# Cross-attention, two layers: GpSimd's subtraction for batch 0 moved from the head to behind that for batch 2

## The chip, the cores and the metric

One NeuronCore of one Trainium2 chip runs the whole kernel. The metric is the device time of one execution in microseconds (us): the median of several runs. All inputs and outputs are 32-bit floats.

## The reference, cut to what matters

Eight batches of 256 queries of width 128 attend to 512 context rows of width 64, twice. The first layer takes the softmax over the queries (axis 1), adds the input and normalises; the second takes it over the context rows and adds its own input.

```python
q = x @ Wq + bq;  k = ctx @ Wk + bk;  v = ctx @ Wv + bv
w = softmax(q @ k.T * scale, axis=queries)
y = layernorm(w @ v + x) * gamma + beta          # first layer
Q = y @ Wq1 + bq1;  K = ctx @ Wk1 + bk1;  V = ctx @ Wv1 + bv1
out = y + (softmax(Q @ K.T * scale, axis=context) @ V) @ Wo + bo
```

## The kernel before, in words

The products with the key weights are folded: instead of q and k, one product per batch and layer makes g = W^T x (97 rows: 64, a bias row, gap and a second bias row), and the scores are context times g. In the first layer this is the g product (line 403, `mm_g0`) and the score products (`mm_s0`, lines 444 and 445); in the second lines 465, 480 and 481 (`mm_g1`, `mm_s1`).

Score products run in a faster rounded 32-bit form (fp32r), so each operand is split into a rounded high part and a low remainder. For the context of batch b there are three pieces in SBUF: the rounded high part once in `cT_h1` (VectorE's cast, line 898, `round_cT_h1`), once more in the upper half of `cT_hl` (a cast by VectorE, line 894, or by ScalarE, line 700, `round_cT_hl`), and the low part in the lower half of `cT_hl`: GpSimd's subtraction of `cT_h1` from the context as loaded (line 281, `low_cT`). For batches 6 and 7 a DMA from GpSimd's queue makes the rounded parts (lines 328 and 332). For g, ScalarE rounds (line 644, `round_g0`), VectorE makes the low part (line 794, `low_g0`) and ScalarE repeats the high one (line 704, `repeat_g0`).

Batches 0 and 1 are an exception in the first layer: their scores (lines 419 and 425) are full 32-bit products of the context as loaded, and need none of the three pieces. Their pieces are first read by the second layer's score products (`mm_s1`, lines 480 and 481). Batch 2 is the first whose first layer needs them.

After the scores, VectorE takes the maximum (lines 807 and 814), ScalarE the exponential with its sum (lines 652, 654 and 661), VectorE the reciprocal of the sum (line 821), GpSimd divides the context by it (line 290, `divide_ctx`, two halves a batch), TensorE multiplies (line 546, `mm_rT`), VectorE copies the result out of PSUM (line 904, `copy_rT`), and TensorE applies the value weights (line 558, `mm_y`). VectorE adds the input, takes mean and variance (lines 829 and 832), GpSimd turns the variance into 1/std (lines 300 to 306, `invert_std`), and the second layer follows.

Every engine has its own order of steps, written out by hand in a loop over i in which each step takes batch i plus or minus some lag; engines meet at semaphores that count. Each engine takes its instructions strictly in this order, so a waiting one holds all behind it. On GpSimd's queue two subtractions stand ahead of the loop, and in round i come: the first division of batch i, the inverse of batch i - 2, the second division of batch i, the subtraction for batch i + 2. TensorE's score product of batch b waits for `cT_ready` to count b + 1 subtractions (line 433), and for g, the casts and free space. VectorE's rounds hold, in this order among others: copy of a result, cast of `cT_hl` for batch 3, maximum, reciprocal, low part of g, maximum, and the cast of `cT_h1` for batch i + 1 (up to batch 5).

SyncE's queue holds the loads and stores, all issued from one list. The functions that the change touches, and what calls them:

Of the kernel before, what the change touches and what calls it, by code (L numbers as in the profile page):

```python
# [62 lines left out]
def build(nc, xT, xr, ctxT, ctx, packA, packB, wv0, residual, out):  # L63
    es = ExitStack()
    with es:
# [127 lines left out]
        cT_ready = sem("cT_ready")  # L193
# [78 lines left out]
        @block.gpsimd  # L272
        def _(pool):
            def low_cT(b):

                if b < EARLY:
                    pool.wait_ge(cT_r1, b + 1)
                else:
                    pool.wait_ge(cT_h1_cast[load_of(b)], 16)
                pool.wait_ge(cT_in[load_of(b)], 16)  # L280
                pool.tensor_tensor(cT_hl[0:L, b], ctxT_sb[0:L, b * M:(b + 1) * M], cT_h1[0:L, b].bitcast(F32), ALU.subtract).then_inc(cT_ready, 1)  # L281

            def divide_ctx(b, h):

                pool.wait_ge(rz0_ready[h], b + 1)
                if b >= 2:
                    pool.wait_ge(rT_mm[h], b - 1)
                pool.wait_ge(c_in[load_of(b)], 16)
                tiles = slice(2 * h, 2 * h + 2)
                pool.tensor_tensor(ctxz[:, b % 2, tiles], ctx_sb[:, b, tiles],  # L290
                                   rz0[:, b % 2, tiles, None].to_broadcast([P, 2, LA]), ALU.mult).then_inc(ctxz_ready[h], 1)

            def invert_std(b):

                i = b % 2
                pool.wait_ge(mv_ready, NT * (b + 1))
                if b >= 2:
                    for n in range(NT):
                        pool.wait_ge(yn_ready[n], b - 1)
                pool.tensor_scalar(var_eps[:, i], mv[:, i, :, 1], EPS, 1.0, ALU.add, ALU.mult).then_inc(vareps_ready, 1)  # L300
                pool.tensor_scalar(nmean[:, i], mv[:, i, :, 0], -1.0, 0.0, ALU.mult, ALU.add).then_inc(nmean_ready, 1)
                pool.wait_ge(vareps_ready, b + 1)
                pool.tensor_tensor(rstd[:, i], var_eps[:, i], halves[:, :], ALU.pow).then_inc(rstd_ready, 1)  # L303
                pool.wait_ge(nmean_ready, b + 1)
                pool.wait_ge(rstd_ready, b + 1)
                pool.tensor_tensor(shift[:, i], nmean[:, i], rstd[:, i], ALU.mult).then_inc(shift_ready, 1)

            def residual1(b):

                i = b % 2  # L310
                if b == 0:
                    pool.wait_ge(prep_dve, ADDED)
                for n in range(NT):
                    pool.wait_ge(yn_ready[n], b + 1)
                pool.tensor_tensor(x1g[:, i], yn[:, i], gamma_bc[:, None, :].to_broadcast([P, NT, E]), ALU.mult).then_inc(x1g_ready, 1)  # L315
                pool.wait_ge(x1g_ready, b + 1)
                if b >= 2:
                    pool.wait_ge(o_ready, b - 1)
                pool.tensor_tensor(x1b[:, i], x1g[:, i], bias_bc[:, None, :].to_broadcast([P, NT, E]), ALU.add).then_inc(x1b_ready, 1)  # L319

            def if_batch(step, b, *half):
                if 0 <= b < B:
                    step(b, *half)


            def cast_cT_h1(n):
                lo, hi = LOADS[n]
                pool.dma_start(cT_h1[0:L, lo:hi], ctxT[:, lo * M:hi * M].rearrange("l (b m) -> l b m", m=M)).then_inc(cT_h1_cast[n], 16)

            def cast_cT_hl(n):  # L330
                lo, hi = LOADS[n]
                pool.dma_start(cT_hl[L:2 * L, lo:hi], ctxT[:, lo * M:hi * M].rearrange("l (b m) -> l b m", m=M)).then_inc(cT_hl_cast[n], 16)

            pool.memset(ident[:, :], 0.0).then_inc(ident_ready, 1)
            pool.wait_ge(ident_ready, 1)
            pool.affine_select(out=ident[:, :], in_=ident[:, :], compare_op=ALU.not_equal, fill=1.0, base=0,
                               pattern=[[-1, P]], channel_multiplier=1).then_inc(ident_ready, 1)
            pool.memset(halves[:, :], -0.5).then_inc(consts_ready, 1)
            pool.wait_ge(consts_ready, 1)
            pool.memset(cT_h1[L:R, 3:8].bitcast(F32), 1.0).then_inc(bias_rows_late, 1)  # L340
            pool.memset(cT_h1[L:R, 0:1].bitcast(F32), 1.0).then_inc(bias_rows_late, 1)
            pool.wait_ge(bias_rows_late, 2)
            pool.wait_ge(cT_r, 2)
            low_cT(0)
            low_cT(1)
            for i in range(0, B + 5):
                if_batch(divide_ctx, i, 0)
                if_batch(invert_std, i - 2)
                if_batch(divide_ctx, i, 1)
                if_batch(low_cT, i + 2)  # L350
                if_batch(residual1, i - 4)
                if i == 1:
                    pool.wait_ge(res_in, 16)
                    pool.tensor_tensor(shift_bc[:, :], res_sb[:, 1], res_sb[:, 2], ALU.add).then_inc(shift_bc_ready, 1)
                if i == 2:
                    cast_cT_h1(6)
                if i == 3:
                    cast_cT_hl(6)

        @block.tensor  # L360
        def _(pe):
# [45 lines left out]
            def mm_s0(b, h):  # L407

                if b == 2:
                    pe.wait_ge(w0_ready[0], 1)  # L410
                    pe.wait_ge(w0_ready[1], 1)
                if b >= 3:
                    pe.wait_ge(w0_ready[h], b)
                if b == 0:
                    pe.wait_ge(g0_f_ready, b + 1)
                    pe.wait_ge(cT_in[load_of(b)], 16)
                    pe.wait_ge(bias_rows, 1)
                    for c, done in ((2 * h, s0_first[h]), (2 * h + 1, s0_mm[h])):
                        t.matmul(s0_chunk(0, c), ctxT_sb[:, c * P:(c + 1) * P], g0_f[:, 0], start=True, stop=True).then_inc(done, 1)
                    return  # L420
                if b == 1:
                    pe.wait_ge(g0_f_ready, 2)
                    pe.wait_ge(cT_in[1], 16)
                    for c in range(2 * h, 2 * h + 2):
                        last = t.matmul(s0_chunk(1, c), ctxT_sb[:, M + c * P:M + (c + 1) * P], g0_f[:, 1], start=True, stop=True)
                    last.then_inc(s0_mm[h], 1)
                    return
                pe.wait_ge(g0_ready, b + 1 - FP)
                if b == 2:
                    pe.wait_ge(bias_rows, 2)  # L430
                if b == 3:
                    pe.wait_ge(bias_rows_late, 2)
                pe.wait_ge(cT_ready, b + 1)
                if b == 3:
                    pe.wait_ge(cT_r, 3)
                elif b < EARLY:
                    pe.wait_ge(cT_ra, 1 if b == 2 else b - 2)
                if b < EARLY:
                    pe.wait_ge(cT_r1, b + 1)
                else:  # L440
                    pe.wait_ge(cT_hl_cast[load_of(b)], 16)
                    pe.wait_ge(cT_h1_cast[load_of(b)], 16)
                for c in range(2 * h, 2 * h + 2):
                    t.matmul(s0_chunk(b, c), cT_hl[:, b, c * P:(c + 1) * P], g0_hh[:, b % 2], start=True, stop=False)  # L444
                    last = t.matmul(s0_chunk(b, c), cT_h1[:, b, c * P:(c + 1) * P], g0_lq[:, b % 2], start=False, stop=True)  # L445
                last.then_inc(s0_mm[h], 1)
# [20 lines left out]
            def mm_s1(b, n):  # L467
                pe.wait_ge(g1_ready, b + 1)
                if b == 0:
                    pe.wait_ge(prep_dve, PREPARED)  # L470
                if b == 0 and n == 0:
                    pe.wait_ge(prep_act, 3)
                    pe.wait_ge(prep_dve, ADDED)
                if b < FP:
                    pe.wait_ge(cT_ready, b + 1)
                    pe.wait_ge(cT_r, b + 1)
                    pe.wait_ge(cT_r1, b + 1)
                if b >= 1:
                    pe.wait_ge(w1_ready[n], b)
                t.matmul(S1[:, n], g1_hh[:, b % 2, n * P:(n + 1) * P], cT_hl[:, b], start=True, stop=False)  # L480
                t.matmul(S1[:, n], g1_lq[:, b % 2, n * P:(n + 1) * P], cT_h1[:, b], start=False, stop=True).then_inc(s1_mm[n], 1)  # L481
# [535 lines left out]
```

## Time and profile before

| what | value |
|---|---|
| median of 3 runs | 76.89 us (76.77 to 77.15) |
| the profiled execution, its own time | 76.75 us |
| span of the profiled execution, first to last instruction | 74.9 us |
| TensorE busy | 69.9 us (93%) |
| VectorE busy | 62.4 us (83%) |
| ScalarE busy | 53.9 us (72%) |
| GpSimd busy | 43.4 us (58%) |
| granted TensorE clock | 1.000 |

The profile is of one execution; its times count from the start of the span. In a row, PE is TensorE (PEld its weight loads), DVE VectorE, ACT ScalarE, POOL GpSimd; L281 is line 281. A timeline row gives start, duration, engine, line, operation, tile written and tiles read, shapes and count; a bracket at its end is idle time of the engine just before it, with what the profile infers to have ended it. A row with xN merges N neighbours. An instruction may be shown to start up to about 0.1 us before the one ahead of it on its engine ends. The chain of waits is followed back from the last instruction, at each step to what released it.

### The profile page before, as it was taken

Reading aid. Unit: us, or ns where it says so; the run is one execution under the profiler, and the core shown is the slowest. Engines: PE = TensorE matmul, PEld = TensorE weight load, DVE = VectorE, ACT = ScalarE, POOL = GpSimd, SP = SyncE. Lnnn points to the kernel's source line nnn. Section 1 sums busy time; section 2 is a strip of 40 time slices with the busy share of each in tenths; the row PEclk is TensorE's granted clock in tenths of the full one; section 3 lists DMA queues with packets and bytes.
Section 4 is the critical chain, followed back from the end, with each engine's and each line's share of the span. In section 5 each row is a group of like instructions: output and inputs, shape, how many; then the busy total and the mean of one; then the engine's idle time right before and its main releaser. Section 6 shows DMA issues by size and latency. Waiting matters only on the chain.

```text
span 74.9 us, 1727 instructions
## 1 busy us (share of the span) xinstructions
PE 69.9 (93%) x435; PEld 51.8 (69%) x435; DVE 62.4 (83%) x182; ACT 53.9 (72%) x158; POOL 43.4 (58%) x84
## 2 busy tenths in 40 slices
PE   5999997999999999869999999999999899999960
PEld 4857855889777796567589758947858458486940
DVE  3668999897999999999959997877879988896640
ACT  2425997897999999959986893872575894939420
POOL 5923976599969589669852726624631970611200
PEclk9999999999999999999999999999999999999999
DMA  0887799999950310000000110020020020200222
GB/s 5 248 236 193 194 323 282 246 353 196 326 150 9 107 33 4 0 0 0 9 0 0 34 36 0 0 74 0 9 70 0 0 74 0 69 1 0 79 70 70
DMA packets 6455, 6.55 MB, mean 88 GB/s; under 512 B 685, under 2 KB 5358, under 8 KB 6446
## 3 DMA queue, kind: packets, MB, share of 16 engines
q1 hardware_dynamic: 6062, 5.72, 27.8%
q0 software_dynamic: 160, 0.52, 2.4%
q10 hardware_dynamic: 224, 0.20, 0.8%
q8 instruction: 4, 0.07, 0.4%
q14 instruction: 5, 0.04, 0.2%
HBM read 5.39 MB, written 1.05 MB: 86 GB/s over the span
## 4 chain that ended last, share of the span: by engine, by line
PE 52%; DVE 24%; issue 7%; ACT 7%; DMA 5%; SPq 2%; DVEq 0%; ACTq 0%
PE WT L546 10%; PE WT L494 8%; PE bank L512 5%; DVE nmax L807 5%; DMA ctxT_sb<-in_ctxT 5%; PE S L480 4%; PE S L481 4%; PE bank L465 3%; PE WT L558 3%; PE bank L570 3%; ACT w L661 3%; DVE g_lq L799 2%; PE S L444 2%; DVE stats L829 2%; DVE cT_h L898 2%
## 5 line engine op out<-in xcount | busy, mean ns | idle before, releaser
L546 PE MATMUL WT<-w,ctxz 128*65 128x256 f32 x64 | 15.3, 382 | 0.0
L546 PEld LDWEIGHTS WT<-w,ctxz 128*65 128x65 f32 x64 | 8.4, 137 | 5.5 <-issue 1.2
L281 POOL TENSOR_TENSOR cT_hl<-ctxT_sb,cT_h 64x512 fp32r<-64x512 f32 x8 | 10.1, 1266 | 2.5 <-DVE cT_hl L894 2.5
L687 ACT ACTIVATE w1T<-WT 128x512 f32<-128x512 f32 x8 | 4.8, 597 | 9.3 <-PE WT L494 9.3
L680 ACT ACTIVATE w<-S,nmax 128x512 f32<-128x512 f32 x16 | 11.0, 688 | 0.2 <-DVE nmax L847 0.2
L847 DVE TENSOR_REDUCE nmax<-S 128x1 f32<-128x512 f32 x16 | 10.9, 680 | 0.2 <-PE S L481 0.2
L494 PE MATMUL WT<-ident,w 128*128 128x128 f32 x64 | 9.7, 276 | 0.8 <-DVE rT L904 0.8
L319 POOL TENSOR_TENSOR x1b<-x1g,bias_bc 128x256 f32<-128x256 f32 x8 | 5.8, 729 | 7.8 <-DVE o_sb L870 7.5
L494 PEld LDWEIGHTS WT<-ident,w 128*128 128x128 f32 x64 | 7.5, 140 | 4.1 <-issue 2.8
L807 DVE TENSOR_REDUCE nmax<-S 128x2 f32<-128x512 f32 x14 | 9.5, 682 | 0.7 <-PE S L445 0.7
L290 POOL TENSOR_TENSOR ctxz<-ctx_sb,rz 128x130 f32<-128x130 f32 x16 | 7.2, 447 | 4.4 <-DVE rz L821 4.3
L480 PE MATMUL S<-cT_hl,g_hh 128*128 128x512 f32 x16 | 7.9, 491 | 0.1
L444 PE MATMUL S<-g_hh,cT_hl 128*128 128x256 f32 x24 | 7.3, 327 | 0.4 <-DVE cT_h L898 0.4
L512 PE MATMUL bank<-w1T,ctx_sb 128*64 128x256 f32 x48 | 6.5, 391 | 0.3 <-DVE o_sb L870 0.3
L652 ACT ACTIVATE w<-S,nmax 128x256 f32<-128x256 f32 x14 | 6.6, 472 | 0.2
L300 POOL TENSOR_SCALAR var_eps<-mv 128x2 f32<-128x2 f32 x8 | 1.5, 192 | 9.0 <-DVE mv L832 8.9
L654 ACT ACTIVATE w<-S,nmax 128x256 f32<-128x256 f32 x14 | 6.6, 471 | 0.0
L481 PE MATMUL S<-cT_h,g_lq 97*128 97x512 f32 x16 | 6.4, 398 | 0.0
L445 PE MATMUL S<-g_lq,cT_h 97*128 97x256 f32 x24 | 6.3, 282 | 0.0
L860 DVE COPY w1T<-WT 128x512 f32<-128x512 f32 x8 | 5.5, 686 | 0.8 <-PE WT L494 0.8
L315 POOL TENSOR_TENSOR x1g<-yn,res_sb 128x256 f32<-128x256 f32 x8 | 5.8, 730 | 0.0
L303 POOL TENSOR_TENSOR rstd<-var_eps,halves 128x2 f32<-128x2 f32 x8 | 5.7, 708 | 0.0
(108 smaller groups left out, 169.4 us busy)
## 6 DMA issues: line engine op xcount, KB each, us to landing
out<-o_sb SPq DMA_DIRECT2D x7, 128.0 KB, 1.8
ctx_sb<-in_ctx SPq DMA_DIRECT2D x6, 130.0 KB, 4.4
xT_sb<-in_xT SPq DMA_DIRECT2D x6, 128.0 KB, 3.5
x_sb<-in_xr SPq DMA_DIRECT2D x6, 128.0 KB, 4.2
ctxT_sb<-in_ctxT SPq DMA_DIRECT2D x5, 128.0 KB, 3.6
pb<-in_packB SPq DMA_DIRECT2D x1, 306.0 KB, 4.4
ctx_sb<-in_ctx SPq DMA_DIRECT2D x1, 260.0 KB, 5.3
xT_sb<-in_xT SPq DMA_DIRECT2D x1, 256.0 KB, 4.8
```

Source lines behind the costliest of these rows:

```text
L281: pool.tensor_tensor(cT_hl[0:L, b], ctxT_sb[0:L, b * M:(b + 1) * M], cT_h1[0:L, b].bitcast(F32), ALU.subtract).then_inc(cT_ready, 1)
L290: pool.tensor_tensor(ctxz[:, b % 2, tiles], ctx_sb[:, b, tiles], rz0[:, b % 2, tiles, None].to_broadcast([P, 2, LA]), ALU.mult).then_inc(c ...
L444: t.matmul(s0_chunk(b, c), cT_hl[:, b, c * P:(c + 1) * P], g0_hh[:, b % 2], start=True, stop=False)
L480: t.matmul(S1[:, n], g1_hh[:, b % 2, n * P:(n + 1) * P], cT_hl[:, b], start=True, stop=False)
L481: t.matmul(S1[:, n], g1_lq[:, b % 2, n * P:(n + 1) * P], cT_h1[:, b], start=False, stop=True).then_inc(s1_mm[n], 1)
L494: last = t.transpose(WT[:, n, c], w1[:, b % 2, n, c * P:(c + 1) * P], ident[:, :])
L512: last = t.matmul((R1T_5 if b == 5 else R1T)[half], ctx_sb[:, b, c, 0:L], w1T[:, b % 2, c], start=(c < 2), stop=(c >= 2))
L546: last = t.matmul(RT, ctxz[:, b % 2, c], w0[:, b % 2, c], start=(c == 0), stop=(c == NM - 1))
L652: a.activation(w0[:, b % 2, 2 * h], s0_chunk(b, 2 * h), ACT.Exp, bias=nmax0[:, b % 2, 2 * h:2 * h + 1], accum_out=z0[:, b % 2, 2 * h:2 * h ...
L680: a.activation(w1[:, b % 2, n], S1[:, n], ACT.Exp, bias=nmax1[:, b % 2, n:n + 1], accum_out=z1[:, b % 2, n:n + 1]).then_inc(w1_ready[n], 1)
L807: v.tensor_reduce(nmax0[:, b % 2, 2 * h:2 * h + 2], scores, AX.X, ALU.max, negate=True).then_inc(nmax0_ready[h], 1)
L847: v.tensor_reduce(nmax1[:, b % 2, n:n + 1], S1[:, n], AX.X, ALU.max, negate=True).then_inc(nmax1_ready[n], 1)
```

## The change

The subtraction for batch 0 leaves the head of GpSimd's queue and goes into round 0 of the loop, behind the subtraction for batch 2. As the count `cT_ready` then rises in the order 1, 2, 0, 3, 4 and so on, batch 2's first score product waits for a count of 2 instead of 3, and the second layer's score products of batches 0 and 1 wait for 3 instead of 1 and 2. Nothing else differs.

```diff
--- before.py
+++ after.py
@@ -341,13 +341,14 @@
             pool.memset(cT_h1[L:R, 0:1].bitcast(F32), 1.0).then_inc(bias_rows_late, 1)
             pool.wait_ge(bias_rows_late, 2)
             pool.wait_ge(cT_r, 2)
-            low_cT(0)
             low_cT(1)
             for i in range(0, B + 5):
                 if_batch(divide_ctx, i, 0)
                 if_batch(invert_std, i - 2)
                 if_batch(divide_ctx, i, 1)
                 if_batch(low_cT, i + 2)
+                if i == 0:
+                    low_cT(0)
                 if_batch(residual1, i - 4)
                 if i == 1:
                     pool.wait_ge(res_in, 16)
@@ -430,7 +431,7 @@
                     pe.wait_ge(bias_rows, 2)
                 if b == 3:
                     pe.wait_ge(bias_rows_late, 2)
-                pe.wait_ge(cT_ready, b + 1)
+                pe.wait_ge(cT_ready, 2 if b == 2 else b + 1)
                 if b == 3:
                     pe.wait_ge(cT_r, 3)
                 elif b < EARLY:
@@ -472,7 +473,7 @@
                     pe.wait_ge(prep_act, 3)
                     pe.wait_ge(prep_dve, ADDED)
                 if b < FP:
-                    pe.wait_ge(cT_ready, b + 1)
+                    pe.wait_ge(cT_ready, 3)
                     pe.wait_ge(cT_r, b + 1)
                     pe.wait_ge(cT_r1, b + 1)
                 if b >= 1:
```

## Rows read from the trace of the kernel before

**Rows 1.** The chain of waits in order of time: start us, us, engine, tile, line.

```profile
7.10 1.93 ACT w L661 x8
...
9.72 0.57 ACT g_hh L644
...
11.47 0.77 DVE cT_h L898
...
17.46 0.57 ACT g_hh L644
...
19.83 0.32 DVE cT_h L898
```

**Rows 2.** Stretches: length, then PE, PEld, DVE, ACT, POOL busy; clock, DMA, GB/s.

```profile
12.26:18.75 6.49, 6.49 (x44) 5.67 (x45) 5.66 (x20) 5.25 (x18) 4.78 (x11) 1.00 1.08 279
18.75:32.28 13.53, 12.80 (x76) 9.69 (x74) 13.30 (x47) 13.12 (x42) 10.87 (x21) 1.00 0.27 86
32.28:54.84 22.56, 22.43 (x147) 17.02 (x148) 19.57 (x59) 16.12 (x48) 13.23 (x29) 1.00 0.05 13
```

**Rows 3.** Timeline of TensorE, 9.3 to 21 us: start us, us, then the instruction.

```profile
9.86 1.95 PE L546 MATMUL WT<-w,ctxz 128*65 128x256 f32 x8
12.26 0.36 PE L444 MATMUL S<-g_hh,cT_hl 128*128 128x256 f32 x1 [0.45 <-DVE cT_h L898]
...
16.27 0.36 PE L444 MATMUL S<-g_hh,cT_hl 128*128 128x256 f32 x1
...
20.25 0.36 PE L444 MATMUL S<-g_hh,cT_hl 128*128 128x256 f32 x1
```

**Rows 4.** Timeline of GpSimd, 5 to 40 us.

```profile
6.75 2.49 POOL L281 TENSOR_TENSOR cT_hl<-ctxT_sb,cT_h 64x512 fp32r<-64x512 f32 x2 [2.49 <-DVE cT_hl L894]
...
10.28 0.40 POOL L290 TENSOR_TENSOR ctxz<-ctx_sb,rz 128x130 f32<-128x130 f32 x1 [0.49 <-DVE rz L821]
10.64 1.26 POOL L281 TENSOR_TENSOR cT_hl<-ctxT_sb,cT_h 64x512 fp32r<-64x512 f32 x1
...
13.89 0.40 POOL L290 TENSOR_TENSOR ctxz<-ctx_sb,rz 128x130 f32<-128x130 f32 x1 [1.40 <-DVE rz L821]
14.25 1.27 POOL L281 TENSOR_TENSOR cT_hl<-ctxT_sb,cT_h 64x512 fp32r<-64x512 f32 x1
...
18.41 1.27 POOL L281 TENSOR_TENSOR cT_hl<-ctxT_sb,cT_h 64x512 fp32r<-64x512 f32 x1
...
21.19 0.19 POOL L300 TENSOR_SCALAR var_eps<-mv 128x2 f32<-128x2 f32 x1 [0.39 <-DVE mv L832]
...
24.86 0.53 POOL L290 TENSOR_TENSOR ctxz<-ctx_sb,rz 128x130 f32<-128x130 f32 x1
```

**Rows 5.** Timeline of VectorE, 4 to 34 us.

```profile
5.74 0.42 DVE L898 CAST cT_h<-ctxT_sb 64x512 fp32r<-64x512 f32 x1 [0.61 <-DMA ctxT_sb<-in_ctxT]
...
8.31 1.21 DVE L898 CAST cT_h<-ctxT_sb 64x512 fp32r<-64x512 f32 x1
9.45 0.67 DVE L807 TENSOR_REDUCE nmax<-S 128x2 f32<-128x512 f32 x1
...
13.05 0.69 DVE L807 TENSOR_REDUCE nmax<-S 128x2 f32<-128x512 f32 x1
...
14.05 0.48 DVE L794 SCALAR_TENSOR_TENSOR g_lq<-bank,bg,g_hh 97x256 fp32r<-97x256 f32 x1 [0.24 <-ACT g_hh L644]
...
15.45 0.40 DVE L898 CAST cT_h<-ctxT_sb 64x512 fp32r<-64x512 f32 x1
...
17.02 0.69 DVE L807 TENSOR_REDUCE nmax<-S 128x2 f32<-128x512 f32 x1 [0.26 <-PE S L445]
...
18.06 0.48 DVE L794 SCALAR_TENSOR_TENSOR g_lq<-bank,bg,g_hh 97x256 fp32r<-97x256 f32 x1 [0.27 <-ACT g_hh L644]
...
24.85 0.29 DVE L908 CAST g_hh<-g_hh 64x256 fp32r<-64x256 f32 x1
```

**Rows 6.** Timeline of ScalarE, 7 to 21 us.

```profile
11.22 0.41 ACT L704 ACTIVATE g_hh<-g_hh 64x256 fp32r<-64x256 f32 x1
```

## The prediction

> **What bounds the kernel now.** I read the chain of waits first, then the busy times by stretch, then the timelines of the engines around batch 0's subtraction. In the chain of waits [rows 1] the head is ScalarE's: four exponentials from 7.10 us, then the rounding of batch 2's g at 9.72. From 12.26 to 18.75 TensorE is busy in all of the 6.49 us of the stretch [rows 2], with the granted clock at 1.00 (the 2.4 GHz level); from 18.75 to 32.28 VectorE is busy 13.30 of 13.53 us; and from 32.28 TensorE again, 22.43 of 22.56. So a delay on VectorE before 32.28 reaches the end, unless a wait takes it up.
>
> The seam at 12.26 is where the change aims. TensorE's row [rows 3] shows 0.45 us idle before batch 2's first score product, put down to a VectorE cast (line 898). The code says otherwise: that product wants the third of these casts, and the one that runs just before 12.26, from 11.47 [rows 1], is the fourth, for batch 3. What came last is GpSimd's subtraction for batch 2, which ends at 10.64 + 1.26 = 11.90 [rows 4]; TensorE starts 0.36 us later, with the rest of its waits in between.
>
> **What goes, step by step.** Moved is one instruction of 1.25 us (2.49 for two [rows 4]) and its two waits, met long before; no DMA is in it, and SyncE's queue is not touched. On GpSimd's queue it passes four instructions: the subtraction for batch 1, both divisions of batch 0 and the subtraction for batch 2.
>
> (a) *GpSimd gets free early.* The subtraction for batch 1 runs alone from 6.75 to 8.02. VectorE's cast for batch 2 took 1.21 us from 8.31 [rows 5] where an unhindered one took 0.42: it ended at 9.52, 0.28 behind GpSimd's end at 9.24. Now it runs from 8.31 to 8.73, and the maximum behind it (9.45 before) starts 0.67 earlier at 8.78, its scores being there by then. The reciprocal behind it, the division that waits for that (10.28) and the subtraction for batch 2 (10.64 [rows 4]) come 0.67 earlier too; the last ends at 11.23. On ScalarE and TensorE this is worth nothing at once: the exponentials of batch 1 queue behind the rounding at 9.72 [rows 1], and TensorE's products for batch 0 fill 9.86 to 11.81 anyway [rows 3].
>
> (b) *Batch 2's scores.* They now wait for ScalarE's copy of g, 11.22 + 0.41 = 11.63 [rows 6], as 11.23 lies before it. From release to start I take up to the 0.36 seen after GpSimd; less is possible, as some waits are passed already. Start 11.63 to 11.99; I take 11.90, a **gain of 0.36** on TensorE, to be handed to batch 3's g product and ScalarE's rounding.
>
> (c) *The new collision.* The moved subtraction runs from 11.23, ending at 12.45 (starts overlap ends by some 0.04). VectorE's cast for batch 3 is ready at 11.47 [rows 1], 0.24 into it. By (a) and the same row, a cast held by GpSimd ends 0.28 (9.52 against 9.24) to 0.34 (11.47 + 0.77 = 12.24 against 11.90) behind GpSimd's end; I take 0.31: it ends at 12.76, not 12.24, so **0.52 late**, as are the copy of batch 0's result, the next cast and the maximum at 13.05 [rows 5]. The lower bound of the hold is none at all (rival 1).
>
> (d) *GpSimd's queue.* Its 1.40 us of idle time before 13.89 [rows 4] swallows the moved instruction; but that division waits for the reciprocal behind the late maximum. So it is 0.52 late, and the subtraction for batch 3 (14.25) ends at 15.52 + 0.52 = 16.04.
>
> (e) *What takes it up.* Before 14.05 VectorE idles 0.24 for g of batch 3 [rows 5], which by (b) comes earlier. With the 0.08 by which its instructions otherwise overlap, 0.32 goes: VectorE is 0.20 late.
>
> (f) *Second collision.* The cast for batch 4 (15.45 [rows 5], running from about 15.53) is ready at 15.73; GpSimd holds it to 16.04, and it ends at 16.35 instead of 15.85: 0.50 late. The 0.26 of idle time at 17.02, again with 0.08, leaves 0.16. TensorE's scores of batch 3 (16.27 [rows 3]) wait for the same subtraction, 16.04 + 0.36 = 16.40, so they come 0.13 late, and with them g at 17.46 [rows 1] and VectorE's step at 18.06 [rows 5]: about 0.15.
>
> (g) *Third collision.* GpSimd has no idle time from 13.89 to 20.8, so its subtraction for batch 4 (18.41) ends at 19.68 + 0.52 = 20.20. The cast for batch 5, ready at 19.83 before [rows 1] and just clear of it, is ready at 19.98, is held, and ends at 20.51 instead of 20.15: **0.36 late**. Batch 4's scores (20.25 [rows 3]) become 20.56, 0.31 late.
>
> (h) *After that* GpSimd waits for VectorE again (0.39 us at 21.19 [rows 4]), so both move by the same 0.36, and VectorE is full to 32.28, where TensorE takes over [rows 2]. Nothing gives it back.
>
> At nothing I cost the division for batch 1 that now follows the moved instruction, half a microsecond late: TensorE wants it at about 14 us, a microsecond later (cover gone, the whole half would show). The two DMA issues on GpSimd's queue behind the subtractions for batches 4 and 5 come 0.5 and 0.36 later; the first is wanted two subtractions on, some 8 us at the 4.16 us between those at 14.25 and 18.41. The new count for the later score product of batches 0 and 1 is reached at 12.45, well before batch 0 gets there (after 20 us).
>
> **Sum:** +0.36 us. The profiled execution took 76.75 us and the median run 76.89; I add to the median: 77.25, told as 77.2. That is 0.47%, just inside the 0.5% (0.38 us) that a measurement can tell.
>
> **A rule beside the rows.** Held casts end 0.28 to 0.34 behind GpSimd [rows 1, 5]. The Trainium skill ("SBUF — State Buffer", section "Who interferes with whom") says that GpSimd and a VectorE cast in its two-port mode share one port pair as an exclusive lock: who starts first keeps it for the whole instruction, the other blocks fully. On the blocking the trace agrees; but by the page the cast's full 0.42 would follow GpSimd's end. Then (c) gives 0.63, the subtraction of (g) ends at 20.31, the cast at 20.73, and the sum would be +0.58 (an estimate by that page), 77.5. I keep the rows.
>
> **Rivals.**
> 1. *The cast isn't held* (faster). If VectorE gets through beside the moved instruction, (b) is all there is: TensorE, ScalarE and the maximum of batch 2 come 0.36 earlier, giving 76.5; with the 0.42 that the cast saves on VectorE as well it could be a little less. It decides by whether the cast at 11.47 ends before about 11.9. Against it: both rows in which such a cast met a running subtraction. For it: the margin is only 0.24 us. Chance 0.20.
> 2. *The cast slips in between.* If the subtraction for batch 2 ends after 11.47, the cast may go first, and ends at 11.8. But then the moved instruction runs to 13.06 and holds the next cast, for batch 3's other half, to 13.37, and the maximum starts at 13.41 instead of 13.05: 0.36 late. By (d) to (g) the subtraction for batch 4 ends at 20.04, the cast for batch 5 at 20.35: +0.20, 77.1. Chance 0.11.
> 3. *A further collision at 24.85* (slower). VectorE's cast there came 0.02 us before GpSimd's division (24.85 [rows 5], 24.86 [rows 4]). If GpSimd comes first in the new order, the cast waits 0.40 for it (a free division takes 0.40, as at 10.28 [rows 4]): 0.36 + 0.40 gives 77.6 to 77.7. For it: so small a lead. Against: by (h) both engines move alike. It decides from a shift of 0.02 us against each other. Chance 0.12.
> 4. *No change:* the waits at 14.05, 17.02 and 18.06 take up everything, and the cast at 19.98 finds GpSimd done: 76.9. It needs GpSimd's 0.52 to shrink below 0.3. Chance 0.09.
>
> **How the numbers follow.** The forecast has 0.48. Its own range is 77.05 to 77.4: the hold may end 0.28 to 0.34 behind, (b) has 0.1 to spare, and the times on GpSimd are rough. It lies across the 0.38 line: 0.27 to no change, 0.21 to slower. Rival 1 gives 0.12 to faster, 0.08 to no change; rivals 2 and 4 give 0.20 to no change; rival 3 gives 0.12 to slower. Together: faster 0.12, no change 0.55, slower 0.33. The range 76.5 to 77.6 leaves out rival 3 and the lower part of rival 1, less than 2 in 10.
>
> **What would show it.** Right: GpSimd's first two subtractions no longer back to back; the cast for batch 2 at about 0.42 us; batch 2's scores at about 11.9; the cast for batch 3 at about 1.3 us, ending behind the moved instruction; the casts for batches 4 and 5 lengthened to some 0.7 and 0.6; VectorE 0.36 late at 20.5 and TensorE's full stretch starting at about 32.6. Wrong: a cast for batch 3 of 0.4 us, or all of VectorE earlier than before at 13.05.

## The result, and the profile after

The changed kernel takes 77.38 us in the median of 22 runs (76.88 to 78.01) against 76.94 us (22 runs) for the kernel before: a ratio of 1.0058, 95% interval 1.0041 to 1.0075, or 0.45 us more (0.32 to 0.58). One run of the kernel before, at 82.66 us, was in a slower state of the chip; ratios here and below leave such runs out. The forecast was 77.2 and +0.36.

The profiled execution took 77.57 us, its span 75.7. Its head, the part ahead of ScalarE's rounding for batch 2, is a little late: that rounding comes at 9.86 instead of 9.72 [rows 1]. The change is not needed to explain this, as a second profile of the kernel before has it at 10.02.

```profile
9.86 0.56 ACT L645 ACTIVATE g_hh<-bank,bg_high,high_g 97x256 fp32r<-97x256 f32 x1
```

So 0.14 us is to be taken off differences between the two profiles ("with the head off" below; the line numbers behind the diff's insertions are one or two higher). GpSimd's timeline in the changed kernel, to be laid beside [rows 4]:

```profile
6.77 1.26 POOL L281 TENSOR_TENSOR cT_hl<-ctxT_sb,cT_h 64x512 fp32r<-64x512 f32 x1 [2.50 <-DVE cT_hl L895]
...
10.16 2.50 POOL L281 TENSOR_TENSOR cT_hl<-ctxT_sb,cT_h 64x512 fp32r<-64x512 f32 x2
...
14.96 1.26 POOL L281 TENSOR_TENSOR cT_hl<-ctxT_sb,cT_h 64x512 fp32r<-64x512 f32 x1
16.18 0.45 POOL L355 TENSOR_TENSOR shift_bc<-res_sb 128x128 f32<-128x128 f32 x1
...
17.62 0.19 POOL L300 TENSOR_SCALAR var_eps<-mv 128x2 f32<-128x2 f32 x1 [0.44 <-DVE mv L833]
...
19.41 1.26 POOL L281 TENSOR_TENSOR cT_hl<-ctxT_sb,cT_h 64x512 fp32r<-64x512 f32 x1
```

VectorE's, beside [rows 5]:

```profile
8.43 0.15 DVE L822 RECIPROCAL rz<-z 128x2 f32<-128x2 f32 x1
8.50 0.40 DVE L899 CAST cT_h<-ctxT_sb 64x512 fp32r<-64x512 f32 x1
8.95 0.69 DVE L808 TENSOR_REDUCE nmax<-S 128x2 f32<-128x512 f32 x1
...
10.46 0.48 DVE L795 SCALAR_TENSOR_TENSOR g_lq<-bank,bg,g_hh 97x256 fp32r<-97x256 f32 x1 [0.74 <-ACT g_hh L645]
...
11.53 1.41 DVE L899 CAST cT_h<-ctxT_sb 64x512 fp32r<-64x512 f32 x1
...
13.76 0.69 DVE L808 TENSOR_REDUCE nmax<-S 128x2 f32<-128x512 f32 x1
...
14.44 0.47 DVE L795 SCALAR_TENSOR_TENSOR g_lq<-bank,bg,g_hh 97x256 fp32r<-97x256 f32 x1
...
15.82 1.10 DVE L899 CAST cT_h<-ctxT_sb 64x512 fp32r<-64x512 f32 x1
...
18.42 0.46 DVE L795 SCALAR_TENSOR_TENSOR g_lq<-bank,bg,g_hh 97x256 fp32r<-97x256 f32 x1
...
20.12 0.84 DVE L899 CAST cT_h<-ctxT_sb 64x512 fp32r<-64x512 f32 x1
```

TensorE's, beside [rows 3]; the last row starts its full stretch:

```profile
11.98 0.36 PE L445 MATMUL S<-g_hh,cT_hl 128*128 128x256 f32 x1
...
13.33 0.71 PE L559 MATMUL WT<-wv_sb,rT 65*128 65x128 f32 x4 [0.19 <-DVE rT L905]
...
21.05 0.36 PE L445 MATMUL S<-g_hh,cT_hl 128*128 128x256 f32 x1 [0.16 <-DVE cT_h L899]
...
33.26 0.63 PE L495 MATMUL WT<-ident,w 128*128 128x128 f32 x4 [0.84 <-DVE rT L905]
```

Two rows of TensorE in the kernel before that belong to them:

```profile
13.25 0.61 PE L558 MATMUL WT<-wv_sb,rT 65*128 65x128 f32 x4
...
32.41 0.63 PE L494 MATMUL WT<-ident,w 128*128 128x128 f32 x4 [0.82 <-DVE rT L904]
```

What to see. The subtractions for batches 2 and 0 now run as a pair from 10.16 to 12.66, with the moved one last. Batch 2's scores start at 11.98, 0.28 before the old 12.26 (0.42 with the head taken off): the purpose of the move is reached. But VectorE's cast for batch 3 takes 1.41 us from 11.53, until 0.28 behind GpSimd's pair; the maximum at 13.76 is 0.57 late with the head off. TensorE itself then idles 0.19 before 13.33 for the result that VectorE copies behind that cast: with the head off, 13.33 is only 0.06 ahead of the old 13.25, so nearly all of the lead is gone at once. The cast for batch 4 takes 1.10 us and the one for batch 5 0.84; before, the rows had 0.40 [rows 5], and 0.32 in the chain [rows 1]. TensorE's full stretch starts at 33.26; before it was 32.41.

### The profile page after: what moved, and what is told of

The parts are those of the page before. It is cut to its first block, busy times and chain, and to the rows that moved or that the text cites. A ratio compares the mean times of both kernels' runs of the same rounds, so it can differ in the third digit from the quotient of the medians.

```text
span 75.7 us, 1727 instructions
## 1 busy us (share of the span) xinstructions
PE 70.8 (94%) x435; PEld 52.3 (69%) x435; DVE 63.1 (83%) x182; ACT 54.1 (71%) x158; POOL 43.2 (57%) x84
## 4 chain that ended last, share of the span: by engine, by line
PE 52%; DVE 28%; issue 10%; ACT 6%; DVEq 0%; ACTq 0%
PE WT L495 8%; PE WT L547 7%; DVE nmax L808 6%; PE bank L513 5%; PE S L370 4%; PE S L481 4%; PE S L482 4%; PE bank L466 3%; PE bank L571 3%; DVE cT_h L899 3%; ACT w L662 3%; DVE stats L830 3%; PE WT L559 2%; DVE g_lq L800 2%; DVE g_lq L795 2%
```

## The experiments

Each is timed against the kernel before; where no ratio stands, there is one profiled execution. "The changed kernel" is the one of the diff above. Positions are given with the head off where two profiles are compared: ScalarE's rounding for batch 2 (9.72 before) stands at 9.86 in the changed kernel, 10.16 in the cut (new place), 9.87 in the mix, 10.03 with the cast for batch 4 earlier, 10.06 in the second profile of the changed kernel and 10.02 in that of the kernel before.

### Is it the instruction or the order?

The moved subtraction was cut to one column, once in the new place and once in the old.

```diff
+                cols = 1 if b == 0 else M
-                pool.tensor_tensor(cT_hl[0:L, b], ctxT_sb[0:L, b * M:(b + 1) * M], cT_h1[0:L, b].bitcast(F32), ALU.subtract).then_inc(cT_ready, 1)
+                pool.tensor_tensor(cT_hl[0:L, b, 0:cols], ctxT_sb[0:L, b * M:b * M + cols], cT_h1[0:L, b, 0:cols].bitcast(F32), ALU.subtract).then_inc(cT_ready, 1)
...
+            pool.memset(cT_hl[0:L, 0].bitcast(F32), 0.0).then_inc(bias_rows_late, 1)
```

New place:

> The changed kernel with batch 0's subtraction cut to one column in its new place (the other 511 columns are filled with zeros ahead of the loop, in GpSimd's idle time: batch 0 loses the low part of its context in the second layer). Theory (the moved instruction holds VectorE's casts): VectorE's cast for batch 3 takes about 0.42 us instead of 1.41, batch 2's scores start at about 11.9, the cast for batch 4 is about 0.4, and the time is 0.3 to 0.5 us under the kernel before. Rival (the changed order and counts cost, not the instruction): the time stays 0.4 us over the kernel before.

Its profile, from a second run:

> The changed kernel with batch 0's subtraction cut to one column in its new place, once more for its profile (batch 0 loses the low part of its context in the second layer). Theory: the cast for batch 3 at about 0.4 us, batch 2's scores at about 11.9, the subtraction for batch 3 from about 14.0. Rival (order and counts cost): the cast long or the scores after 12.2.

Old place:

> The kernel before with the same cut to one column, in the old place at the head (batch 0 loses the low part of its context in the second layer). Theory: with the instruction gone, its place no longer matters: GpSimd's subtraction for batch 2 ends at about 11.2, and the time is that of the cut in the new place within 0.2 us, 0.3 to 0.5 us under the kernel before. Rival (the order costs): this one is faster than the cut in the new place by 0.4 us or more.

Measured: 0.9951 (0.9932 to 0.9969) in the new place, 0.38 us under the kernel before; 0.9931 (0.9907 to 0.9955) in the old, 0.53 under. VectorE and TensorE in the cut in the new place:

```profile
11.83 0.40 DVE L901 CAST cT_h<-ctxT_sb 64x512 fp32r<-64x512 f32 x1
```

```profile
12.28 0.36 PE L447 MATMUL S<-g_hh,cT_hl 128*128 128x256 f32 x1
```

The cast for batch 3 takes 0.40 us, and the scores start at 12.28 - 0.44 = 11.84. With the instruction gone its place hardly matters (the intervals overlap), and no cost of the changed order and counts can be told from the noise. In the new place the full instruction costs 0.38 + 0.45 = 0.83 us, in the old some 0.5: part of its 1.26 us is paid in either place, and more of it in the new one.

### Out of the moved subtraction's way

VectorE's cast for batch 3 goes ahead of the low part of g for batch 2, into idle time that the move itself made there (the 0.74 us before 10.46 in the changed kernel; the casts are counted by one semaphore in order of the batch, so nothing else changes).

```diff
                     invert_z0(0, 1)
+                    round_cT_h1(3)
                     low_g0(2)
...
-                if i < 5:
+                if i < 5 and i != 2:
                     if_early(round_cT_h1, i + 1)
```

On the changed kernel (the mix):

> The changed kernel with one edit on VectorE: its cast for batch 3 (line 899) runs ahead of the low part of g for batch 2, in the 0.74 us in which VectorE idles there, so that the moved subtraction no longer finds it waiting. Theory: that cast takes about 0.42 us; the cast of batch 3's other half is asked for at about 12.3 and held to about 12.95, so the maximum comes at about 13.0 as in the kernel before; GpSimd's subtraction for batch 3 starts at about 14.2, no later casts are held, and the time is within 0.2 us of the kernel before, or up to 0.3 under it. Rival (GpSimd's queue is late by itself): the subtraction for batch 3 still starts at about 14.8 and the time stays 0.4 us over the kernel before.

On the kernel before:

> The kernel before (batch 0's subtraction in the head) with VectorE's cast for batch 3 ahead of the low part of g for batch 2, the same edit as in the faster mix. Theory (the move and the earlier cast are worth something only together: the move brings batch 2's scores forward, the cast keeps VectorE out of the moved subtraction's way): VectorE has no idle time there as its cast for batch 2 is held to 9.5 us, so the low part of g for batch 2 comes about 0.25 late, batch 2's scores still start at about 12.2, and the time is within 0.2 us of the kernel before. Rival (the earlier cast is the whole gain): 0.4 us under the kernel before.

Measured: the mix 0.9946 (0.9923 to 0.9970), **0.42 us under the kernel before** and 0.87 under the changed one, more than the 0.3 that was expected at most; on the kernel before 1.0004 (0.9973 to 1.0035), no change, as expected. The mix, VectorE and then GpSimd:

```profile
9.54 0.40 DVE L899 CAST cT_h<-ctxT_sb 64x512 fp32r<-64x512 f32 x1
...
12.34 0.61 DVE L895 CAST cT_hl<-ctxT_sb 64x512 fp32r<-64x512 f32 x1
12.98 0.69 DVE L808 TENSOR_REDUCE nmax<-S 128x2 f32<-128x512 f32 x1
...
13.77 0.48 DVE L795 SCALAR_TENSOR_TENSOR g_lq<-bank,bg,g_hh 97x256 fp32r<-97x256 f32 x1
```

```profile
10.16 2.50 POOL L281 TENSOR_TENSOR cT_hl<-ctxT_sb,cT_h 64x512 fp32r<-64x512 f32 x2
...
14.18 1.27 POOL L281 TENSOR_TENSOR cT_hl<-ctxT_sb,cT_h 64x512 fp32r<-64x512 f32 x1
```

The cast takes 0.40 at 9.54. The next one, batch 3's other half, is held for 0.19 (0.61 instead of 0.42) by the moved subtraction's end, yet the maximum comes at 12.98 - 0.15 = 12.83, before the old 13.05, and GpSimd's subtraction for batch 3 at 14.18 - 0.15 = 14.03, before the old 14.25 [rows 4]. As they stand, 12.98 and 14.18 are what was expected (13.0 and 14.2); the expectation fell short in what follows from them. The low part of g for batch 3 comes at 13.77 - 0.15 = 13.62, 0.43 before the old 14.05 [rows 5], so the 0.42 that TensorE gained at batch 2's scores is not lost again. The cast alone, on the kernel before, VectorE and then TensorE:

```profile
8.58 1.29 DVE L898 CAST cT_h<-ctxT_sb 64x512 fp32r<-64x512 f32 x1
...
10.47 0.40 DVE L898 CAST cT_h<-ctxT_sb 64x512 fp32r<-64x512 f32 x1
10.79 0.47 DVE L794 SCALAR_TENSOR_TENSOR g_lq<-bank,bg,g_hh 97x256 fp32r<-97x256 f32 x1
```

```profile
12.72 0.35 PE L444 MATMUL S<-g_hh,cT_hl 128*128 128x256 f32 x1 [0.46 <-POOL cT_hl L281]
```

Here the cast for batch 2 still takes 1.29 us, the low part of g at 10.79 follows the added cast with no idle time, and batch 2's scores start at 12.72 (0.34 of it head), released by GpSimd's subtraction, line 281. So neither part gains alone; together they do. The last row also names the releaser that the row of before [rows 3] had put down to a cast.

### How long the second hold is, and what it costs

The cast for batch 4 was held longer than the subtraction for batch 3 lasts: that ends at 16.22, line 355 ran next until 16.63, and the cast ended at 16.92. First the addition of line 355 was moved away.

```diff
-                if i == 1:
-                    pool.wait_ge(res_in, 16)
-                    pool.tensor_tensor(shift_bc[:, :], res_sb[:, 1], res_sb[:, 2], ALU.add).then_inc(shift_bc_ready, 1)
                 if i == 2:
                     cast_cT_h1(6)
+                    pool.wait_ge(res_in, 16)
+                    pool.tensor_tensor(shift_bc[:, :], res_sb[:, 1], res_sb[:, 2], ALU.add).then_inc(shift_bc_ready, 1)
```

> The changed kernel with GpSimd's addition of two rows (line 355, which follows the subtraction for batch 3) moved behind its next DMA issue. Theory (the cast for batch 4 was held through two instructions, as the addition took the port ahead of it): the cast for batch 4 ends 0.3 us behind the subtraction for batch 3, at 0.7 to 0.8 us instead of 1.10, and the time falls by 0.1 to 0.3 us against the changed kernel, to 0.1 to 0.3 over the kernel before. Rival (the addition is no part of it): that cast still takes about 1.1 us and the time stays 0.4 us over the kernel before.

Measured: 1.0077 (1.0048 to 1.0105), no better than the changed kernel. GpSimd, then VectorE:

```profile
14.82 1.26 POOL L281 TENSOR_TENSOR cT_hl<-ctxT_sb,cT_h 64x512 fp32r<-64x512 f32 x1
16.05 0.40 POOL L290 TENSOR_TENSOR ctxz<-ctx_sb,rz 128x130 f32<-128x130 f32 x1
17.43 0.19 POOL L300 TENSOR_SCALAR var_eps<-mv 128x2 f32<-128x2 f32 x1 [0.98 <-DVE mv L832]
```

```profile
15.68 1.04 DVE L898 CAST cT_h<-ctxT_sb 64x512 fp32r<-64x512 f32 x1
```

The theory fell in one point: the addition is not special. Now the division (16.05 to 16.45) went ahead of the waiting cast, which ends at 16.72, again 0.27 behind it. What stands is that the cast was held through two instructions. Next, that cast was taken out of the way.

```diff
+                if i == 3:
+                    round_cT_h1(4)
                 if i > 2:
...
-                if i < 5:
+                if i < 5 and i != 3:
                     if_early(round_cT_h1, i + 1)
```

> The changed kernel with only VectorE's cast for batch 4 moved, ahead of the low part of g for batch 3, so that it no longer meets the subtraction for batch 3. Theory (step (f) of the prediction missed the length of this hold, and its price reaches the end through GpSimd, whose inverse of the deviation waits for VectorE's variance): the cast takes about 0.4 us, VectorE still reaches the low part of g for batch 4 about 0.2 us late, as TensorE's scores of batch 3 wait for that subtraction, but GpSimd's subtraction for batch 4 ends about 0.4 us earlier than in the changed kernel, the cast for batch 5 is held 0.2 us or less, and the time is 0.2 to 0.4 us under the changed kernel. Rival (what counts is the first hold alone): the time stays that of the changed kernel.

Measured: 1.0007 (0.9980 to 1.0034), 0.39 us under the changed kernel: nearly the whole loss is back, though the cast for batch 3 is still held (1.25 us in this profile, where the changed kernel had 1.41). VectorE, then GpSimd:

```profile
14.44 0.40 DVE L899 CAST cT_h<-ctxT_sb 64x512 fp32r<-64x512 f32 x1
...
18.50 0.48 DVE L795 SCALAR_TENSOR_TENSOR g_lq<-bank,bg,g_hh 97x256 fp32r<-97x256 f32 x1 [0.27 <-ACT g_hh L645]
...
20.19 0.40 DVE L899 CAST cT_h<-ctxT_sb 64x512 fp32r<-64x512 f32 x1
```

```profile
18.99 1.26 POOL L281 TENSOR_TENSOR cT_hl<-ctxT_sb,cT_h 64x512 fp32r<-64x512 f32 x1
```

The low part of g for batch 4 (18.50, 0.13 late with the head off) waits 0.27 us for ScalarE as it did before [rows 5]; GpSimd's subtraction for batch 4 comes at 18.99 - 0.31 = 18.68, in the changed kernel at 19.41 - 0.14 = 19.27; and the cast for batch 5 is not held at all. So the first hold is mostly paid for by TensorE's earlier start and VectorE's idle times; what reaches the end comes from the second and third. One control is missing: the same edit on the kernel before was not run, so what the earlier cast is worth by itself is not known.

Whether the long second hold is chance was asked with a second profile of the changed kernel:

> The changed kernel once more, for a second profile. If the cast for batch 4 loses to GpSimd's next instruction by rule, it takes 1.0 to 1.1 us again; if it is a matter of chance, it may end 0.3 us behind the subtraction for batch 3, at about 0.7 us. The casts for batches 3 and 5 are long in either case (1.3 to 1.4 and 0.7 to 0.8 us).

```profile
16.00 1.10 DVE L899 CAST cT_h<-ctxT_sb 64x512 fp32r<-64x512 f32 x1
...
31.12 0.29 DVE L909 CAST g_hh<-g_hh 64x256 fp32r<-64x256 f32 x1
```

It took 1.10 us again, and in both profiles the cast was ready 0.32 us before the subtraction's end (15.90 for 16.22 in the first). Where a cast did go next at the end of the instruction that held it, it had been ready for 0.43 us or longer, or for 0.19 or less, and once for 0.33 (the mix's cast at 12.34). A test of the seam itself, the moment between two instructions that follow each other on GpSimd, was a third subtraction in the head of the kernel before:

> The kernel before with a third subtraction in the head, right behind the two (it writes to a spare buffer that nobody reads). VectorE's cast for batch 2 is asked for about 0.85 us before the second one ends. If the waiting cast takes the port at the seam, it ends 0.3 us behind the second subtraction, at 1.2 us, and the third is stretched; if GpSimd's next instruction takes it, the cast takes some 2.4 us. The time is above the kernel before by more than 0.3 us, as GpSimd's subtraction for batch 2 comes later.

GpSimd, then VectorE:

```profile
7.06 2.49 POOL L282 TENSOR_TENSOR cT_hl<-ctxT_sb,cT_h 64x512 fp32r<-64x512 f32 x2 [2.80 <-DVE cT_hl L896]
9.51 1.44 POOL L347 TENSOR_TENSOR spare<-ctxT_sb,cT_h 64x512 fp32r<-64x512 f32 x1
```

```profile
8.54 1.28 DVE L900 CAST cT_h<-ctxT_sb 64x512 fp32r<-64x512 f32 x1
...
17.94 1.09 DVE L900 CAST cT_h<-ctxT_sb 64x512 fp32r<-64x512 f32 x1
```

There the waiting cast (ready at 8.62, 0.92 before the end at 9.54) went first, ending at 9.82, and the third subtraction was stretched to 1.44 us. The same profile has the other outcome too: the cast for batch 4 at 17.94, ready 0.32 before the end of the subtraction for batch 3 (18.02 for 18.34), was again held through two instructions, to 19.03, in a kernel without the move. So at a seam either can go first; what decides it stays open.

### The race behind the head, and the best version

The prediction's third rival named a cast whose order against GpSimd hangs on 0.02 us. The kernel before was profiled once more:

> The kernel before once more, for a second profile: how much of the difference between the profiles lies in the head, ahead of GpSimd's first subtraction. That subtraction starts up to 0.4 us later than 6.75, with the loads; behind it every distance is as in the first profile, within 0.1 us, up to VectorE's copy at 30.1, where 0.02 us decide who goes first.

VectorE, GpSimd, then TensorE:

```profile
30.41 0.29 DVE L908 CAST g_hh<-g_hh 64x256 fp32r<-64x256 f32 x1
30.73 0.64 DVE L889 TENSOR_SCALAR yn<-y,mv,rstd 128x128 f32<-128x128 f32 x1
```

```profile
30.41 0.88 POOL L319 TENSOR_TENSOR x1b<-x1g,bias_bc 128x256 f32<-128x256 f32 x1
```

```profile
32.44 0.63 PE L494 MATMUL WT<-ident,w 128*128 128x128 f32 x4 [0.56 <-DVE rT L904]
```

At 30.41 the copy of g for batch 1 (line 908) now came first and took 0.29 us; in the first profile it lost by 0.02 and took 0.85. The changed kernel does both as well (31.12 above, 0.29). But winning this race is worth only about half of that: VectorE's next instruction, line 889, is now the one that GpSimd's sum (line 319) holds, 0.64 us where the first profile had 0.34. So TensorE's full stretch starts at 32.44 - 0.30 = 32.14 here, 0.27 before the 32.41 of the first profile, while the copy is 0.56 shorter.

A wait keeps GpSimd's sum back until the copy is done, added to the mix and, alone, to the kernel before.

```diff
                 pool.wait_ge(x1g_ready, b + 1)
+                if b == 0:
+                    pool.wait_ge(g1_ready, 2)
```

> The faster mix (batch 0's subtraction moved, VectorE's cast for batch 3 earlier) with one wait added: GpSimd's sum for the residual of batch 0 (line 319, from 29.82 in that mix) waits for VectorE's copy of g for batch 1 in the second layer, which it beat to the start by 0.014 us and held to 0.87 us. Theory (a hold costs VectorE its length wherever VectorE is full): that copy takes 0.29 us, TensorE's full stretch starts 0.2 to 0.5 us earlier, and the time is 0.2 to 0.4 us under the mix, 0.6 to 0.8 under the kernel before. Rival (VectorE waits behind that copy for GpSimd's inverse of the deviation anyway): within 0.15 us of the mix.

> The kernel before with only the added wait: GpSimd's sum for the residual of batch 0 waits for VectorE's copy of g for batch 1. Theory (every hold in VectorE's full stretch has its own price, and the prices add up): the copy takes 0.29 us, and the time is 0.2 to 0.5 us under the kernel before, so the rest of the fastest mix's 1.0 us comes from the move with the earlier cast. Rival (the move is what counts in that mix): within 0.15 us of the kernel before. Other rival (the move gives nothing): 0.8 us or more under it.

Measured: the mix with the wait takes 76.00 us, 0.9877 (0.9842 to 0.9911), **0.95 us under the kernel before**, the best of all and more than the expected 0.6 to 0.8; the wait alone 0.9930 (0.9904 to 0.9955), 0.54 under, a little more than the expected 0.2 to 0.5. With the mix's 0.42 the two add up to 0.96. With the wait alone, VectorE and GpSimd:

```profile
30.72 0.34 DVE L891 TENSOR_SCALAR yn<-y,mv,rstd 128x128 f32<-128x128 f32 x1
```

```profile
30.83 0.83 POOL L321 TENSOR_TENSOR x1b<-x1g,bias_bc 128x256 f32<-128x256 f32 x1 [0.51 <-DVE g_hh L910]
```

The wait does more than win the race: GpSimd's sum starts behind line 889 as well, which takes its 0.34. In the best version, VectorE and TensorE:

```profile
29.99 0.29 DVE L911 CAST g_hh<-g_hh 64x256 fp32r<-64x256 f32 x1
```

```profile
31.73 0.63 PE L497 MATMUL WT<-ident,w 128*128 128x128 f32 x4 [0.27 <-DVE rT L907]
```

The copy takes 0.29 us, and TensorE waits 0.27 us, instead of the 0.84 of the changed kernel, before its full stretch, which starts at 31.73.

## Why the prediction was right or wrong

The direction and the mechanism came out as forecast: VectorE is held by the moved subtraction. The likeliest case was told as +0.36 and measured as +0.45, inside its own range of 77.05 to 77.4 by the median; the most chance lay on no change, and the 0.58% lies just beyond the 0.5% line, its interval on both sides. That the number came so near is in part luck: two terms of the sum were too small, and the profiles show about twice the forecast delay (below). By the steps, with the head off:

- (a) held: the cast for batch 2 took 0.40, the maximum came at 8.95 and the subtraction for batch 2 at 10.16 (forecast 9.97 + 0.14 = 10.11).
- (b) held: scores 0.42 earlier, forecast 0.36. The sum did not follow what became of it on TensorE: all but 0.06 went at once, in the wait for VectorE's copy at 13.33.
- (c), (d), (e) held: the cast for batch 3 ends 12.94 - 12.24 - 0.14 = 0.56 late (0.52), the subtraction for batch 3 0.57 (0.52), the low part of g 0.25 (0.20). The moved subtraction came first, as the lead of 0.24 said; rivals 1 and 2 did not come up.
- **(f) failed in its size.** It let the cast for batch 4 end 0.31 behind the subtraction, 0.50 late; it ended behind the *next* instruction too, 16.92 - 15.85 - 0.14 = 0.93 late. "GpSimd holds it to 16.04" took for granted that a waiting cast goes first at a seam. Part of the excess was taken up: at 18.42 VectorE is only 0.22 late (0.15), as the idle time of 0.27 before that step, which the sum had not used, went too.
- **(g)** carried the rest: GpSimd's inverse waits 0.44 us at 17.62 for the late variance, so its subtraction for batch 4 is 0.86 late, not 0.52, and the cast for batch 5 ends 20.96 - 20.15 - 0.14 = 0.67 late, not 0.36. That GpSimd "has no idle time" there was true only of the old order.
- (h) held, with the larger delay from (g) in it: TensorE's full stretch is 0.71 late, where the forecast had 0.36, about what VectorE was behind the cast for batch 5 (0.67). In the two second profiles it is 33.15 - 0.34 against 32.44 - 0.30, 0.67.

The profiles so differ by 0.7 us, the medians by 0.45. The profiled executions of the kernel before (76.75, 76.79) lie below its median, those of the changed one (77.57, 77.47) above. The head and the race at 30.1 move the profiles by 0.3 us each; whether they, or seams that fall the other way in other runs, make up the 0.25 was not shown.

On the page named in the prediction ("SBUF — State Buffer" of the Trainium skill): that the later one is blocked for the whole instruction agrees with every long cast here. The sum worked out by it (+0.58) was too high for the runs and too low for the profiles, by two errors that pull apart: the cast's full 0.42 is not what follows the hold, and one hold lasted for two instructions. A free cast takes 0.32 from when it is ready (8.58 to 8.90; its row starts 0.08 earlier), and a held one mostly ends 0.28 behind GpSimd's recorded end, so the rows' price was the better one.

Rival 3, at 24.85, did not happen; its like at 30.1 was there all along, in both kernels. What rival 4 describes is close to the kernel with the cast for batch 4 earlier: there the waits took up nearly everything.

## What to carry to other kernels

Moving an instruction into "idle" time of its engine needs a look at which other engine it can hold at that moment: here the same 1.26 us cost 0.5 us in the head and 0.8 us where VectorE's cast for batch 3 was ready. Move both halves together: the instruction, and the cast that would wait for it. And follow a delay through each idle time in turn: the first hold was mostly absorbed, the ones that it set off were not. The same holds for a race won: here the next instruction paid half of the gain back.

## What the runs showed of the hardware

- A cast that waits for GpSimd does not always go next. Ready 0.32 us before the end of GpSimd's instruction it lost to the following one, in four profiles (15.90 for 16.22, 16.09 for 16.41, 15.77 for 16.09, 18.02 for 18.34); ready 0.92 before, it won, and once at 0.33.
- Two starts 0.02 us apart or less decide whether the same copy of g takes 0.29 or 0.86 us. When it takes 0.29, the next instruction takes 0.64 instead of 0.34, so about half of the 0.57 is left (0.27 at TensorE's full stretch).
- With the third subtraction in the head, TensorE idled 1.41 us for the division behind it, and ran its next stretch at half the clock. TensorE, and the stretches (the granted clock is the third number from the end):

```profile
11.36 3.56 PE L548 MATMUL WT<-w,ctxz 128*65 128x256 f32 x8 [1.41 <-POOL ctxz L291]
```

```profile
12.00:13.00 1.00, 1.00 (x3) 0.47 (x2) 1.00 (x1) 0.97 (x4) 1.00 (x2) 0.50 1.07 362
...
15.00:16.00 1.00, 1.00 (x9) 0.92 (x9) 0.94 (x3) 0.06 (x1) 0.00 (x0) 1.00 1.08 354
```

The granted clock is 0.50 (the 1.2 GHz level) at 12 to 13 us, and 1.00 again at 15 to 16; the eight products take 3.56 us instead of 1.95 [rows 3]. That one execution took 79.53 us, 2.6 above the median before, and 1.61 us is what these products alone took longer; so its time is no price of the third subtraction. In the profile of the changed kernel the clock stayed at 1.00.
